# A vision tower on Trainium2: TensorE's order within one attention step

**Profiler page.** One profiled execution on the slowest core, in us unless ns is written; L12 is line 12 of the kernel. 1 busy time (PEld: TensorE's weight loads), 2 busy tenths in 40 slices (PEclk: granted clock), 3 DMA queues, 4 the chain that ended last, 5 costly groups with the idle time before them and its releaser, 6 DMA issues. The chain is left out here.

```text
span 793.2 us, 15732 instructions
## 1 busy us (share of the span) xinstructions
PE 681.4 (86%) x5071; PEld 597.5 (75%) x5071; DVE 577.9 (73%) x1080; ACT 509.6 (64%) x1029; POOL 492.5 (62%) x748
## 2 busy tenths in 40 slices
PE   1899999999966899999998139999898899799795
PEld 1888898889864466666665129999898888799795
DVE  4688988898855577777763847887777767587583
ACT  6787787787732566666663217787767677487472
POOL 4458787878863155544554465776776776776673
PEclk9999999999997899999998558999999999899898
DMA  8554776677655444544212355766666667576420
GB/s 267 180 186 143 247 234 199 209 240 229 197 149 160 124 118 133 141 133 124 67 56 74 129 171 170 266 198 215 197 219 198 214 198 253 174 227 204 139 71 1
DMA packets 80562, 135.88 MB, mean 171 GB/s; under 512 B 10818, under 2 KB 59425, under 8 KB 80481
## 3 DMA queue, kind: packets, MB, share of 16 engines
q1 hardware_dynamic: 72416, 121.04, 49.0%
q0 software_dynamic: 7920, 13.44, 5.4%
q10 hardware_dynamic: 144, 0.39, 0.1%
HBM read 112.24 MB, written 27.79 MB: 177 GB/s over the span
## 5 line engine op out<-in xcount | busy, mean ns | idle before, releaser
L133 DVE TENSOR_TENSOR w_lo<-w_in,w_hi 128x512 fp32r<-128x512 f32 x138 | 118.6, 862 | 0.0
L1187 ACT ACTIVATE hidden<-wide,b_cols 128x256 f32<-128x256 f32 x184 | 76.9, 468 | 52.3 <-PE wide L139 52.2
L137 PE MATMUL bank<-w_hi,hidden_hi 128*128 128x256 f32 x368 | 107.9, 293 | 0.0
L138 PE MATMUL bank<-w_lo,hidden_hi 128*128 128x256 f32 x368 | 106.0, 288 | 0.0
L876 DVE TENSOR_REDUCE neg_max<-wide 128x8 f32<-128x1024 f32 x64 | 77.9, 1223 | 38.6 <-PE wide L525 34.7
L139 PE MATMUL bank<-w_hi,hidden_lo 128*128 128x256 f32 x368 | 105.9, 288 | 0.0
L137 PE MATMUL wide<-slotT_hi,w_hi 128*128 128x256 f32 x368 | 104.4, 284 | 1.4 <-DVE slotT_lo L133 1.4
L138 PE MATMUL wide<-slotT_lo,w_hi 128*128 128x256 f32 x368 | 104.2, 283 | 0.0
L139 PE MATMUL wide<-slotT_hi,w_lo 128*128 128x256 f32 x368 | 104.2, 283 | 0.0
L683 ACT ACTIVATE dots_hi<-wide,inv_norm 128x384 fp32r<-128x384 f32 x96 | 55.9, 582 | 48.5 <-PE wide L139 46.7
L1090 POOL DMA_INDIRECT out<-finished,scatter_ids x46 | 55.7, 1211 | 50.4 <-POOL scatter_ids L1087 34.6
(11 more groups left out here) (202 smaller groups left out, 2004.6 us busy)
## 6 DMA issues: line engine op xcount, KB each, us to landing
w_in<-in_L_ffn_W SPq DMA_DIRECT2D x46, 1024.0 KB, 5.8
xT_in<-in_xT SPq DMA_DIRECT2D x32, 512.0 KB, 4.0
xin<-in_x SPq DMA_DIRECT2D x32, 512.0 KB, 3.9
q_terms<-terms SPq DMA_DIRECT2D x96, 128.0 KB, 3.2
qT<-q_terms SPq DMA_DIRECT2D x32, 384.0 KB, 3.9
residual_rows<-row SPq DMA_DIRECT2D x32, 128.0 KB, 2.3
normed_rows<-row SPq DMA_DIRECT2D x32, 128.0 KB, 1.7
b_rows<-in_L_ffn_b SPq DMA_DIRECT2D x23, 128.0 KB, 5.3
```

Of the source, the lines that this page charges most:

```text
L133: return nc.vector.tensor_tensor(dst, src, hi_part.bitcast(fp32), ALU.subtract)
L137: nc.tensor.matmul(acc, a_hi, b_hi, start=first, stop=False)
L138: nc.tensor.matmul(acc, a_hi, b_lo, start=False, stop=False)
L1187: last = nc.scalar.activation(hidden[:, c, :], wide[:, p, (c % 2) * SLOT_TOKENS:(c % 2 + 1) * SLOT_TOKENS], ACT.Silu, bias=b1_cols[k][:, c ...
```

**Old kernel.**

| What | Value |
|---|---|
| median of three runs | 792.83 us (791.69 to 797.17) |
| profiled execution | 794.99 us, span 793.2 us |
| PE busy over the span | 681.4 us (86%) |
| DVE, ACT, POOL busy | 577.9, 509.6, 492.5 us |
| 300 to 320 us: PE, DVE, ACT, POOL busy | 20.00, 15.82, 13.31, 9.99 us |
| granted clock, 280 to 420 us | 1.00 |
| step beginning at 276.51 us (no second-norm work yet) | 4.99 us, with 0.22 us of PE idle until the copy of the maxima |
| step beginning at 266.81 us (no output product yet) | 4.70 us, with 0.76 us of PE idle until the exponential |
| step beginning at 408.02 us (no scores left) | 5.04 us, with 0.51 us of PE idle until the `pvT` copy |

**Reference program.**

```python
# x: (32, 4, 128, 256): 32 batches of 4 views, 128 tokens, 256 features
h = tok(x)                                  # similarity mixing and product
h = h + attn(layernorm(h))                  # 16 query heads, one key/value head
h = h + ffn(layernorm(h))                   # top-1 of 8 experts

def attn(x):
    Q = (x @ Wq + bq).reshape(b, s, 16, 16)
    K, V = x @ Wk + bk, x @ Wv + bv
    scores = einsum('bqhd,bkd->bhqk', Q, K) * scale
    probs = softmax(scores, axis=-1)
    context = einsum('bhqk,bkd->bqhd', probs, V)
    return context.reshape(b, s, 256) @ Wo + bo
```

**Modification.** Only the order of TensorE's work in an attention step is changed. Both transposed score halves come first; the gate and the values follow; the transposes of the second norm and of the values stand ahead of and between the two score halves; the output product follows the second score half. The other engines keep their orders, and the semaphores are the same.

```diff
                     if 0 <= t - 3 < B:
                         scores_T(0, t - 3)
+                    if 0 <= t - 3 < B:
+                        scores_T(1, t - 3)
                     if 0 <= t - 9 < B:
                         gate(t - 9)
                     if 0 <= t - 4 < B:
                         values(t - 4)
-                    if 0 <= t - 3 < B:
-                        scores_T(1, t - 3)
+                    if 0 <= t - 8 < B:
+                        xn2_transposes(t - 8)
                     if t < B:
                         scores(0, t)
+                    if 0 <= t - 4 < B:
+                        values_back(t - 4)
+                    if t < B:
+                        scores(1, t)
                     if 0 <= t - 6 < B:
                         output_product(t - 6)
-                    if t < B:
-                        scores(1, t)
-                    if 0 <= t - 8 < B:
-                        xn2_transposes(t - 8)
-                    if 0 <= t - 4 < B:
-                        values_back(t - 4)
                     if 0 <= t - 5 < B:
                         context_transposes(t - 5)
```

**After the run.** New time over old: 1.0069, so slower.

The changed kernel took 798.99 us (median of 20 runs, 793.14 to 802.68) against 792.95 us before (20 runs, 789.09 to 797.70). The ratio, taken from all the runs and not from the two medians, is 1.0069, with a 95% interval of 1.0048 to 1.0090: slower by 5.5 us, between 3.8 and 7.1. The profiled execution took 797.63 us.

A forecast was written before the change was run, and what follows sets the result against it. The prediction took TensorE to bound the attention steps, 5.28 us each. Full steps lose 6 us, three early ones 1.5, two before gain 0.3, the last come out even; it wrote 792.8 + 6.7, about 799.5 us, range 795.5 to 803.5.

The forecast's parts named there:

- Its mechanism for the full steps: Some 24 full attention steps: TensorE newly waits for ScalarE's pvT copy, losing 0.25 us each, 6 us.
- No gain to be had in the steady steps: Steady attention steps: TensorE does not wait there, so unstalled work stays 5.28 us per step.
- TensorE reaches the value transposes at 3.01 us of the step: Steady step, new order: 5.28 - 1.36 - 0.91 = 3.01 us into the step TensorE comes to the value transposes.
- The copy releases them at 3.21 us: Steady step: value transposes can start at 1.02 + 2.19 = 3.21 us, a stall of 0.20 us.
- The restart: Steady step, after the stall at the value transposes: about 0.05 us more.
- The exponentials hold the copy: Steady step: ScalarE copies the value products only after both exponentials, and the value transposes need that copy.
- The first steps lose 1.2 us on balance: Early attention steps: three without second-norm work lose about 1.5 us, two before them gain some 0.3 us.
- The last three steps come out even: Last three attention steps the prediction counted: no net gain or loss.
- 6 + 1.5 - 0.3: Attention stage: 24 full steps lose 6 us, three early steps lose 1.5 us, two before them gain 0.3 us.
- ways not to be slower: Steady steps: copy no later than TensorE (costlier seams, 0.2 us, or ScalarE ahead), or seams shrink 0.25 us; about 793 us.
- Seams that would give 0.25 us a step back: Steady steps: seams between kinds of matmul shrink by 0.25 us per step, leaving about 793 us.

**Why the prediction was right, and where it missed.**

The prediction gave 799.5 us (795.5 to 803.5) and the kernel took 798.99 us. Its mechanism for the full steps, a new wait for ScalarE's copy, held. That the number came so close is luck in part: a step cost less than forecast, and the steps after the last scores more.

**The cause.** The change puts TensorE's transposes of the value products between the two score halves, where they must wait for ScalarE's copy of these products. This makes the steady step 5.45 us instead of 5.27, 4.19 us over 24 full steps, of 6.90 us that the traced attention stage grew in all. Putting these transposes back behind the second score half, with all else as changed, brought the step to 5.26 us and the kernel from 1.0069 to 1.0039 of the time before (the two intervals overlap).

**No gain to be had in the steady steps: held.** TensorE had no wait there at a granted clock of 1.00. Moving only the second transposed half up left the step at 5.26 us and the kernel at 0.9992 of its time (0.9962 to 1.0023).

**TensorE reaches the value transposes at 3.01 us of the step: held.** From the parts after the change it is 2.58 + 0.45 = 3.03 us.

**The copy releases them at 3.21 us: 0.10 us too late.** They started at 3.11 us. The prediction took the two exponentials one after the other as 1.02 us each; in the changed kernel the pair takes 1.94 us, 0.10 us less than 2.04, so the wait was 0.08 us and not 0.20. The restart cost 0.06 us, forecast 0.05. A seam of about 0.05 us came on top that the prediction didn't have: the second-norm transposes right behind the value products take 0.27 us to the next start, and 0.22 us where they stood before. Less small shifts of the rest, a step lost 0.17 us and not 0.25, which makes 4.19 us over the 24 and not 6. The Trainium skill states under "ScalarE: Activation LUTs", section "What ACT_TABLE_LOAD costs", that activations back to back overlap by about 93 ns. The trace agrees, with 0.10 us here.

**The exponentials hold the copy: right, but only half of it.** The prediction named one chain. There are two of nearly the same length. With the value products ending 0.34 us sooner the transposes still started at 3.11 us: the exponentials alone hold the copy. With the copy on VectorE and no exponentials before it they started at 3.19 us: the value products, which end 2.37 us into the step, and a copy of 0.59 to 0.69 us behind them hold it as well. Only with both eased did they start at 2.85 us, and the step fell from 5.62 to 5.35 us.

**The first steps lose 1.2 us on balance: close**, with 1.13 us in the trace, but in other parts. Of the three early steps without second-norm work, forecast at 0.5 us each, one lost 0.17, one 0.67 and one 0.45 us, and the two before them gained 0.17 us together and not 0.3. The last of the three is 5.45 us long, since the way through the copy sets it: 3.11 us, and then 2.34 us from the value transposes to the next step. The one before it took 5.67 us, by a wait that the prediction didn't have: TensorE idles 0.44 us ahead of the second transposed half, which by the code has to wait for VectorE's maxima and starts 0.10 us after their end (269.85 + 1.23 = 271.08). In the changed kernel:

```profile
269.85 1.23 DVE L876 TENSOR_REDUCE neg_max<-wide 128x8 f32<-128x1024 f32 x1
...
271.18 0.59 PE L536 MATMUL wide<-qT,kT 98*128 98x512 bf16 x2 [0.44 <-issue]
```

**The last three steps come out even: nearly so, but the steps after them were put at nothing, and they lost.** The three steps that still have transposed scores but no new scores gained 0.29 us together. The steps behind them lost 1.87 us, so that the end of the stage lost 1.58 us. The rows of the kernel before and then of the changed one, all engines:

```profile
427.56 0.15 DVE L907 TENSOR_TENSOR logits<-bank,gate_bias 128x8 f32<-128x8 f32 x1
...
427.87 0.39 PE L583 MATMUL bank<-ident,row 128*128 128x128 f32 x2
```

```profile
429.35 1.03 PE L573 MATMUL bank<-wo_w,contextT 128*128 128x256 f32 x4
...
430.42 0.42 DVE L898 TENSOR_TENSOR row<-bank,hb_all 128x256 f32<-128x256 f32 x1 [2.37 <-PE bank L573]
...
432.05 0.15 DVE L907 TENSOR_TENSOR logits<-bank,gate_bias 128x8 f32<-128x8 f32 x1
...
432.35 0.41 PE L583 MATMUL bank<-ident,row 128*128 128x128 f32 x2 [1.41 <-DVE logits L907]
```

The output product now stands behind the value transposes. VectorE, which takes its work in order, adds the residual only at 430.42, and so comes to the gate's bias only at 432.05. The second-norm transposes, now early in the step, wait 1.41 us for it, and 0.77 and 0.99 us in the next two steps. The place between the score halves has no part in this: the kernel with the value transposes behind both halves has the same order where no scores are left, and shows the same three waits. Where the output product stayed ahead of the value and second-norm transposes, in the kernel with only the second transposed half moved up, as in the kernel before, they are 0, 0 and 0.51 us. Whether the output product's new place or that of the second-norm transposes does more of it, no run tells.

**The sum.** The prediction's own terms, 6 + 1.5 - 0.3, make 7.2 us, about 800.0 us; it wrote 6.7. The measured parts make 1.13 + 4.19 + 1.58 = 6.90 us in one traced execution, beside 5.5 us (3.8 to 7.1) in the measured ratio. Against the 7.2, the full steps were forecast 1.8 us too dear, and the end of the stage was put 1.6 us too cheap; the two nearly cancel.

Of the ways not to be slower that the prediction named, one came in small: ScalarE did run ahead, by 0.10 us. Seams that would give 0.25 us a step back did not come.

**What to carry to other kernels.**

In an engine that never waits, a new order can bring in waits and can give back little more than seams (here about 0.05 us each). Judge it by two times for each moved piece, when the engine comes to it and when its input is released, both counted from the step's start. Follow every chain to that release, since here two ended within 0.1 us of each other, and easing one gained nothing. And look at the steps at either end apart from the full ones, to the very last: the part of the change that gave nothing in the full steps shortened three of the last ones by 1.9 us, and the whole change lengthened those behind them by as much. Before a difference at a stage's end is put down to the order, compare the granted clock there.

**What was not expected of the hardware.**

Two exponentials of 128x1024 back to back took 1.94 us, one alone 1.02 us. The same copy of 128x512 from the accumulators took 0.59 us on ScalarE and 0.69 us on VectorE, while VectorE started it only 0.02 us earlier in the step (2.44 against 2.46 us). A wait of 0.08 us ahead of matmuls was not noted as idle time at all, because the modelled end of the matmul before covers it: it had to be found from the distances between starts. The same last matmuls of the stage, with the copies between them, took 2.74 us at a mean granted clock of 0.90 and 3.56 us at 0.51; two kernels with the same order in this stretch had 0.50 and 0.92 there. What decides when the clock falls, these runs don't show.
